# Two gated transformer layers: scores of the second attention in four banks at one place, next rows and queries in halves

### What is the reference?

```python
def _L1_xattn_ref(q, k, v, Wq, bq, Wk, bk, Wv, bv, Wo, bo):
    B, LQ, LKV = (2, 1024, 77)         # 2048 rows of 256 in all, 77 keys
    qh = (q @ Wq + bq).reshape(B, LQ, 16, 16).transpose(0, 2, 1, 3)
    kh = (k @ Wk + bk).reshape(B, LKV, 16, 16).transpose(0, 2, 1, 3)
    vh = (v @ Wv + bv).reshape(B, LKV, 16, 16).transpose(0, 2, 1, 3)
    attn = jax.nn.softmax(jnp.einsum('bhqd,bhkd->bhqk', qh, kh) * 0.25, axis=-1)
    concat = jnp.einsum('bhqk,bhkd->bhqd', attn, vh).transpose(0, 2, 1, 3).reshape(B, LQ, 256)
    return concat @ Wo + bo

x = x + tanh(g_xattn[0]) * attention_0(layernorm(x), ctx)     # one head
x = x + tanh(g_ffn[0])   * ffn_0(layernorm(x))                # fixed point, piecewise GELU
x = x + tanh(g_xattn[1]) * _L1_xattn_ref(layernorm(x), ctx, ctx, ...)
x = x + tanh(g_ffn[1])   * experts(layernorm(x))              # 8 experts, top 2, capacity 512
```

### Which lines change?

The scores move from three banks (2 to 4), three pairs to a bank, to four banks (1 to 4), one for each strip of 32 rows, two pairs to a bank, and all eight pairs are issued at one place. VectorE's and ScalarE's parts go from 12 and 4 heads to 8 and 8. Turned rows, queries and logits then have bank 0 alone, so the next chunk's rows are turned in two halves and projected in two halves, on either side of the values' product. The heads of tile t - 2 are turned beside the last two turns of tile t - 1, and one copy moves both.

```diff
-        SC = PS[:, 2:5, :]
+        SC = PS[:, 1:5, :]
+        T0 = PS[:, 0, :]
...
-            def scores(t, i):
+            def scores(t):
...
-                if i >= 1:
-                    pe.wait_ge(c_scores, 3 * t + i)
-                for pair in score_set(i):
-                    m, strip = divmod(pair, 4)
-                    rows = slice(32 * strip, 32 * strip + 32)
-                    bank, slot = divmod(pair, 3)
-                    o = SC[:, bank, 2 * KEYS * slot:2 * KEYS * slot + 2 * KEYS]
...
-                    ins = pe.matmul(o, qT[rows, m, here], Kpar[rows, m, b, :, :], start=True, stop=True)
+                for m in range(KD):
+                    for strip in range(4):
+                        rows = slice(32 * strip, 32 * strip + 32)
+                        o = SC[:, strip, 2 * KEYS * m:2 * KEYS * (m + 1)].rearrange("p (h k) -> p h k", h=2)
+                        ins = pe.matmul(o, qT[rows, m, here], Kpar[rows, m, b, :, :], start=True, stop=True)
                 ins.then_inc(c_scores, 1)
...
+            def transpose_half(c, k):
+                r = round_of(2, c)
+                if k == 0:
+                    pe.wait_ge(xn_ready, r + 1)
+                    T_free()
+                else:
+                    pe.wait_ge(first_lo, c)
+                for i in range(4):
+                    ins = pe.transpose(T0[:, P * i:P * i + P], xn[:, r % 2, i, P * k:P * k + P], ident[:, :])
+                ins.then_inc(tr_ready if k else first_turned, 1)
...
             for t in range(1, NT + 2):
...
-                    scores(t, 0)
+                    scores(t)
...
                     ins.then_inc(c_trB, 1)
-                if t < NT:
-                    scores(t, 1)
...
                     for q in range(2):
                         ins = turn(s, 8 + q, AT0[:, P * q:P * q + P])
-                    ins.then_inc(c_trA, 1)
+                if t >= 2:
+                    pe.wait_ge(c_conc, t - 1)
+                    if t > NT:
+                        pe.wait_ge(c_copA, 2 * NT)
+                    for k in range(KD):
+                        ins = pe.transpose(AT0[:, P * (2 + k):P * (3 + k)], conc[:, t % 2, P * k:P * k + P], ident[:, :])
+                ins.then_inc(c_trA, 1)
                 if t < NT:
-                    scores(t, 2)
                     if t % 4 == 2 and c + 1 < NC:
-                        transpose_x(round_of(2, c + 1))
+                        transpose_half(c + 1, 0)
                     if t % 4 == 3 and c + 1 < NC:
-                        queries_of(c + 1)
+                        queries_of(c + 1, 0)
...
                             pe.wait_ge(c_copA, 2 * s + 2)
-                            if t >= 2:
-                                turn_heads(t - 2)
...
-                if t > NT:
-                    turn_heads(t - 2)
+                if t % 4 == 3 and c + 1 < NC:
+                    queries_of(c + 1, 1)
                 if t >= 2:
...
                     ins.then_inc(c_wo, 1)
+                if t % 4 == 2 and c + 1 < NC:
+                    transpose_half(c + 1, 1)
```

VectorE's part:

```diff
             def shift(t):
-                dve.wait_ge(c_scores, 3 * t + 2)
+                dve.wait_ge(c_scores, t + 1)
...
-                dve.tensor_reduce(mx[:, 12:16], rest, AX_X, ALU.max, negate=True).then_inc(c_max, 1)
-                dve.wait_ge(c_scores, 3 * t + 3)
...
+                dve.tensor_reduce(tops[0], halves[0], AX_X, ALU.max, negate=True).then_inc(c_max, 1)
+                link(dve.tensor_reduce(tops[1], halves[1], AX_X, ALU.max, negate=True))
+                dve.wait_ge(c_max, t + 1)
+                for m in range(KD):
+                    dve.tensor_tensor(eC[:, t % 2, HH * m:HH * m + HH, :].rearrange("p (b h) k -> p b h k", b=4),
+                                      halves[m], bcast(tops[m].unsqueeze(3), [P, 4, 2, KEYS]),
+                                      ALU.add).then_inc(c_shift, 1)
```

More of the change, by code:

```diff
@@ L184, in flamingo_gated_two_layers @@
         eC = view(0, 2, HEADS, KEYS)
-        eT = view(2464, 2 * KJ, P)
+        eT = view(2464, 8, P)
         qT = view(4096, KD, 512)
         conc = view(6080, 2, D)
-        concT = view(6592, 2, KD, P)
+        tail = view(6592, 2 + KD, P)
+        concT = tail[:, 2:2 + KD, :]
         yC = view(7104, 2, D + NE)
@@ L266, in flamingo_gated_two_layers @@
         slot_sums = PS[:, 7, 0:96]
-        LG = PS[:, 1, 0:4 * NE].rearrange("p (t e) -> p t e", t=4)
-        def score_set(i):
-            return [pair for pair in (i, 3 + i, 6 + i) if pair < HEADS // 2]
+        LG = PS[:, 0, 0:4 * NE].rearrange("p (t e) -> p t e", t=4)
         x_loaded = [sem(f"x_loaded{c}") for c in range(NC)]
@@ L317, in flamingo_gated_two_layers @@
         rest_ready = sem("rest_ready")
+        first_turned = sem("first_turned")
+        first_hi = sem("first_hi")
+        first_lo = sem("first_lo")
         xhi_ready = sem("xhi_ready")
@@ L353, in flamingo_gated_two_layers @@
         c_conc = sem("c_conc")
-        c_ctr = sem("c_ctr")
-        c_ctcopied = sem("c_ctcopied")
         c_wo = sem("c_wo")
@@ L420, in round_used @@
             elif s == 2:
-                eng.wait_ge(q_ready, c + 1)
+                eng.wait_ge(q_ready, KD * (c + 1))
                 eng.wait_ge(lgT_ready, c + 1)
@@ L537, in _ @@
             save(2)
-            sp.wait_ge(c_scores, 3 * NT)
+            sp.wait_ge(c_scores, NT)
             sp.dma_start(b2e_bc, b2.rearrange("e d -> (e d)").partition_broadcast(P)
@@ L689, in x_hi, with x_hi_half @@
                 act.activation(xT_hi[:, r % 2, :, 0:n], T[:, :, 0:n], ACT.Copy).then_inc(xhi_ready, 1)
+            def x_hi_half(c, k):
+                r = round_of(2, c)
+                if k == 0:
+                    act.wait_ge(first_turned, c)
+                    round_used(act, r - 2)
+                else:
+                    act.wait_ge(tr_ready, turns_to(r))
+                act.activation(xT_hi[:, r % 2, k, :], T0, ACT.Copy).then_inc(xhi_ready if k else first_hi, 1)
             def x_rest(r):
@@ L824, in ffn_output, with copy_queries @@
                 act.activation(xn[:, (c + 1) % 2, :, :].bitcast(I32), O, ACT.Copy, scale=256.0).then_inc(o_free, 1)
[L826 to L831, removed]
+            def copy_queries(c, m):
+                act.wait_ge(q_ready, KD * c + m + 1)
+                act.activation(qT[:, m, :], T0 if c else T[:, m, :], ACT.Identity,
+                               bias=biasT[:, BQ1 + m:BQ1 + m + 1]).then_inc(q_copied, 1)
             act.activation(minus_ident, ident[:, :], ACT.Copy, scale=-1.0).then_inc(minus_ready, 1)
@@ L860, in _ @@
                 if g == NB_PAIRS:
-                    copy_queries(0)
+                    for m in range(KD):
+                        copy_queries(0, m)
                 if g >= 1:
@@ L895, in _ @@
                                    ACT.Copy).then_inc(c_copB, 1)
-                    act.wait_ge(c_trA, 2 * s + 2)
-                    n = HK - (KJ - 1) * P
-                    act.activation(eT[0:n, 8:10, :], AT0[0:n, 0:2 * P].rearrange("p (j n) -> p j n", j=2),
+                if t >= 1:
+                    act.wait_ge(c_trA, min(2 * t, 2 * NT + 1))
+                    here = slice(2 if t > NT else 0, 2 if t == 1 else 4)
+                    act.activation(tail[:, here, :], AT0.rearrange("p (j n) -> p j n", j=4)[:, here, :],
                                    ACT.Copy).then_inc(c_copA, 1)
@@ L901, in _ @@
                 if t % 4 == 2 and c + 1 < NC:
-                    x_hi(round_of(2, c + 1))
+                    x_hi_half(c + 1, 0)
                 if t % 4 == 3 and c + 1 < NC:
-                    copy_queries(c + 1)
+                    copy_queries(c + 1, 0)
                 if t in COLUMNS_AT:
                     copy_logits(COLUMNS_AT[t])
-                if t >= 2:
[L908 to L911, removed]
                 if t < NT:
-                    for i, heads in enumerate((slice(0, 12), slice(12, 16))):
+                    for i, heads in enumerate((slice(0, HH), slice(HH, HEADS))):
                         act.wait_ge(c_shift, 2 * t + 1 + i)
@@ L916, in _ @@
                                        ).then_inc(c_exp, 1)
+                    if t % 4 == 2 and c + 1 < NC:
+                        x_hi_half(c + 1, 1)
+                    if t % 4 == 3 and c + 1 < NC:
+                        copy_queries(c + 1, 1)
                     if t == 0:
@@ L1157, in ffn_residual, with x_lo_half @@
                                          op1=ALU.add).then_inc(x2_ready, 1)
+            def x_lo_half(c, k):
+                r = round_of(2, c)
+                if k == 0:
+                    dve.wait_ge(first_hi, c)
+                else:
+                    dve.wait_ge(xhi_ready, turns_to(r) - NC)
+                dve.tensor_tensor(xT_lo[:, r % 2, k, :], T0, xT_hi[:, r % 2, k, :].bitcast(F32),
+                                  ALU.subtract).then_inc(xlo_ready if k else first_lo, 1)
             def shift(t):
```

(83 more changed lines are left out.)

### Where does the old version spend its time?

One profiled execution on the slowest core, in us unless ns is written; L12 is line 12 of the kernel. 1 busy time (PEld: TensorE's weight loads), 2 busy tenths in 40 slices (PEclk: granted clock), 3 DMA queues, 4 the chain that ended last, 5 costly groups with the idle time before them and its releaser, 6 DMA issues.

```text
span 509.3 us, 8629 instructions
## 1 busy us (share of the span) xinstructions
PE 479.0 (94%) x3258; PEld 407.4 (80%) x3258; DVE 383.8 (75%) x771; ACT 258.0 (51%) x396; POOL 147.5 (29%) x123
## 2 busy tenths in 40 slices
PE   6999999999999999999999759999999999999991
PEld 4777789898887777777777528988999998999991
DVE  4799999899998867979778896557667575748441
ACT  2667788776865654555546314344434443444120
POOL 4364100010001202212013127115072827354253
PEclk9999999999999999999999979999999999999997
DMA  6523000000000001210311543035364737372041
GB/s 209 157 83 73 24 2 1 0 1 1 1 2 0 24 19 42 84 54 31 125 42 42 167 134 98 18 72 143 105 137 145 154 105 164 94 168 47 1 42 20
DMA packets 37166, 36.06 MB, mean 71 GB/s; under 512 B 6458, under 2 KB 35974, under 8 KB 36998
## 3 DMA queue, kind: packets, MB, share of 16 engines
q1 hardware_dynamic: 30665, 27.65, 17.6%
q0 software_dynamic: 6144, 7.66, 9.1%
q10 hardware_dynamic: 317, 0.21, 0.1%
HBM read 27.70 MB, written 8.39 MB: 71 GB/s over the span
## 4 chain that ended last, share of the span: by engine, by line
PE 65%; DVE 23%; issue 6%; ACT 3%; DMA 2%; POOL 1%; DVEq 0%; ACTq 0%; POOLq 0%
PE PS L1477 14%; PE PS L1478 14%; PE PS L1479 14%; PE PS L1893 5%; PE PS L1837 4%; PE PS L1750 3%; DVE tmp L1139 3%; DVE tmp L1128 3%; DVE hT_lo L1147 3%; PE PS L1497 3%; PE PS L1902 3%; DVE tmp L1116 1%; DVE xn L995 1%; DVE nmaxC L1170 1%; DVE tmp L1119 1%
## 5 line engine op out<-in xcount | busy, mean ns | idle before, releaser
L1477 PE MATMUL PS<-w_hi,hT_hi 128*128 128x256 f32 x384 | 110.3, 287 | 0.1
L1479 PE MATMUL PS<-w_hi,hT_lo 128*128 128x256 f32 x384 | 108.6, 283 | 0.0
L1478 PE MATMUL PS<-w_lo,hT_hi 128*128 128x256 f32 x384 | 108.6, 283 | 0.0
L939 ACT ACTIVATE tmp<-PS,biasT 128x512 f32<-128x512 f32 (+1 forms) x80 | 43.8, 600 | 111.0 <-PE PS L1479 111.0
L664 POOL DMA_INDIRECT out<-tmp,dst_idx x32 | 55.8, 1744 | 99.5 <-DVE tmp L1433 92.8
L1477 PE MATMUL PS<-xT_hi,w_hi 128*128 128x512 f32 (+1 forms) x224 | 81.1, 362 | 0.4 <-DVE xT_lo L1003 0.4
L1478 PE MATMUL PS<-xT_lo,w_hi 128*128 128x512 f32 (+1 forms) x224 | 80.7, 360 | 0.0
L1479 PE MATMUL PS<-xT_hi,w_lo 128*128 128x512 f32 (+1 forms) x224 | 80.5, 359 | 0.0
L1477 PEld LDWEIGHTS PS<-w_hi,hT_hi 128*128 128x128 f32 x384 | 73.4, 191 | 3.3 <-issue 2.3
L1478 PEld LDWEIGHTS PS<-w_lo,hT_hi 128*128 128x128 f32 x384 | 73.5, 191 | 0.8
L1479 PEld LDWEIGHTS PS<-w_hi,hT_lo 128*128 128x128 f32 x384 | 73.5, 191 | 0.0
(11 more groups left out here) (261 smaller groups left out, 865.8 us busy)
## 6 DMA issues: line engine op xcount, KB each, us to landing
w_raw<-in_L_ffn_w SPq DMA_DIRECT2D x72, 256.0 KB, 3.3
residual<-in_x SPq DMA_DIRECT2D x4, 512.0 KB, 5.5
out<-residual SPq DMA_DIRECT2D x3, 512.0 KB, 4.5
normed_rows<-xn SPq DMA_DIRECT2D x3, 512.0 KB, 2.9
kv<-in_L_ffn_b SPq DMA_DIRECT2D x1, 1024.0 KB, 6.6
tmp<-in_L_xattn_Wq SPq DMA_DIRECT2D x2, 256.0 KB, 5.6
out<-residual SPq DMA_DIRECT2D x2, 256.0 KB, 5.1
normed_rows<-xn SPq DMA_DIRECT2D x2, 256.0 KB, 4.0
```

What stands on the lines that cost most here:

```text
L939: act.activation(gD[:, G % 2, f, 0:P * n], H[:, G % 2, f, 0:P * n], ACT.Gelu, bias=biasT[:, col:col + 1]).then_inc(e_gelu, 1)
L1477: pe.matmul(o, lh, rh, start=start, stop=False, skip_group_check=skip)
L1478: pe.matmul(o, lh, rl, start=False, stop=False, skip_group_check=skip)
L1479: return pe.matmul(o, ll, rh, start=False, stop=stop, skip_group_check=skip)
```

### How fast was the old version?

| what | value |
|---|---|
| time, median of 3 (lowest to highest) | 511.42 us (511.19 to 511.64) |
| span of the profiled execution | 509.3 us |
| TensorE matmul, busy | 479.0 us (94%) |
| TensorE weight load, busy | 407.4 us (80%) |
| VectorE, busy | 383.8 us (75%) |
| ScalarE, busy | 258.0 us (51%) |
| GpSimd, busy | 147.5 us (29%) |
| score matmuls of the second attention run | from 155.1 to 278.1 us |

### What was expected?

TensorE was taken to bound the second attention. Its gain of 0.75 to 0.9 us per tile, some 12 to 14 us over 15 rounds, less a third for VectorE, left 8.5 us: 503.0 us, range 499.0 to 507.5.

### Did it help?

Change in run time: -3.1%.

| | before | after |
|---|---|---|
| time, median | 511.34 us (511.19 to 511.64) | 495.36 us (495.30 to 495.49) |
| ratio of the times | | 0.9687 (0.9675 to 0.9698) |
| span of the profiled execution | 509.3 us | 493.8 us |
| TensorE matmul, busy | 479.0 us | 461.0 us |
| VectorE, busy | 383.8 us | 381.7 us |

The difference lies in the second attention: 15.3 us in the stretch above, 0.8 us ahead of it (the first turn starts at 162.7 against 163.5 us), and the rest of the kernel, routing and experts, takes 219.2 us against 218.6.

A forecast was written before the change was run, and what follows sets the result against it.

The forecast's parts named there:

- TensorE set the pace: Second attention: TensorE is busy 32.46 of 32.80 us in one quarter, VectorE 27.25 us.
- what the burst would cost: Scores of a tile: eight score matmuls in one place over four banks take 0.80 us, against 1.40 for three bursts.
- turns behind a burst cost more: Turns after a burst: 0.59 us for four against 0.44; one group leaving the burst's shadow gives 0.14 us.
- first step: the sum of TensorE's gain: Second attention: TensorE gets 0.75 to 0.9 us shorter per tile, some 12 to 14 us over 15 full rounds.
- turning the heads beside the last turns: Heads' turns leave the middle of the values' product, for a gain of nothing or 0.1 us a tile.
- second step: VectorE's share: Second attention: TensorE and VectorE wait for each other by turns, taking back a third of the gain; 8.5 us remain.
- route to a slower kernel: Bank 0 alone for turned rows, queries, logits: 1 us waits in two rounds of four, scores 1.25 us, about 514 us.

### Why was the prediction right about the direction and wrong about the size?

The forecast was 503.0 us, with a range from 499.0 to 507.5; the kernel took 495.36 us against 511.34.

**Main cause, shown.** The eight pairs of heads are scored in one burst, with one PSUM bank for each strip of 32 rows, where there were three bursts in three banks between the turns. With only the next rows and queries handled in halves the kernel took 510.97 us; with the new scores added to that, 497.59 us. That is 13.4 of the 16.0 us, and TensorE's busy time fell with it from 478.6 to 464.2 us. (VectorE's and ScalarE's parts went from 12 and 4 heads to 8 and 8 in the same step; that was not tried by itself.) The mechanism is in the chain of waits: a burst (a group of score matmuls without other work between them) took 0.46 or 0.47 us whether it had two, three or four pairs, and eight pairs in one take 0.74 us. The work right behind a burst paid 0.09 to 0.20 us, its shadow. Bursts and turns together fell from 2.79 to 1.99 us a round, 12.0 us over 15 rounds, and the third burst's shadow on other work gave 2.4 us more: the 14.4 us of TensorE's time. The Trainium skill, TensorE: Matmul & The Clock Gate, section "The mechanism", has matmuls on different row groups run concurrently, the span being one matmul's duration and about 4 ns for each further tile; the equal lengths for two, three and four pairs agree with that.

**Which half of it matters.** Neither does it alone. Three bursts put at one place in the old banks gave 2.3 us (509.21 us), since each waited for the end of the one before and they grew from 1.40 to 1.68 us. Two bursts of four pairs at two places gave 501.21 us, 5.85 us short of the whole. In the new layout the matmuls that share a bank also share a strip, and the kernel has no semaphore between them. The new layout and the missing semaphores were changed together, and no run parts them. The Trainium skill, TensorEngine Tiling (Array Packing), section "Gotcha 1: PSUM Pressure", says that different row tiles cannot access one bank at the same time; no run here tried it.

**Right: TensorE set the pace, and what the burst would cost.** The prediction put eight pairs in one burst at 0.80 us, measured 0.74; it said that turns behind a burst cost more, and one group of turns did come out of that shadow (0.81 us for six turns, against 0.59 and 0.36). It said that turning the next rows and projecting the queries in halves only moves work: alone that took 510.97 us, ratio 0.9992.

**Wrong, first step: the sum of TensorE's gain.** It was put at 12 to 14 us. TensorE's busy time fell by 18.0 us (479.0 to 461.0), and with VectorE's maxima taken over 8 of the 77 keys in both kernels, so that VectorE seldom held TensorE up, the time fell by 17.5 us (509.01 to 491.47). The sum as written was also loose: its terms, 0.60 us for the burst, 0.14 for the turns and nothing or 0.1 for the heads, make 0.74 to 0.84 us a round, 11.1 to 12.6 us over 15. Two terms were too small. The third burst's shadow was left out, because it fell on the values, queries, turned rows or logits and not on turns: 0.09 to 0.20 us a round (0.43 us for a first matmul of the queries that otherwise takes 0.23), 2.4 us over 15 rounds. And turning the heads beside the last turns was put at "nothing or 0.1" us a tile. It removed a wait of the output projection for the copy of the heads (1.16 us against 0.89). With the heads turned in the old place TensorE was busy for 464.2 us and the kernel took 497.59 us, so this is worth 3.2 us of TensorE's time and 2.2 us in the end.

**Wrong, second step: VectorE's share.** The prediction took back a third of the gain, because a quarter of the stage would then need 29.5 us of TensorE and 27.5 of VectorE in unlike rounds. VectorE did get that full, 27.18 of 28.59 us. It took back about 1.5 us: 16.0 us of gain against the 17.5 with the smaller maxima. TensorE's idle time in the whole stage grew only from 3.43 to 5.62 us: its waits for VectorE's add behind the output projection came to 2.5 us in five places before and to 3.5 us in three after. One reason is in the trace of such a round. There the gain isn't lost: all scores now stand ahead of the wait, and what TensorE does behind it, up to the product with the values, fell from 2.93 to 1.50 us (0.44 us of it only moved to a later place), while VectorE's own stretch stayed at about 5 us (4.93 and 5.21). Why the nearly full VectorE did not make more rounds wait is not shown.

The two steps together, about 4.5 us of gain not counted (17.5 against some 13) and about 3 us taken back too much (some 4.5 against 1.5), are the 7.6 us between forecast and measurement.

The prediction's route to a slower kernel, bank 0 as a bottleneck with waits of 1 us in two rounds of four, did not come about: with the next rows and queries put through bank 0 in halves and nothing else changed, the time stayed the same (510.97 us), and after the whole change TensorE was idle for only 0.92 us in four rounds.

### What carries over to other kernels?

When matmuls on strips of 32 rows are mixed with matmuls on all 128 rows, count the bursts and what stands behind each one, whatever its kind: here turns, values, queries, turned rows and logits all took longer right behind a burst. Try to give each strip a bank of its own, with no semaphore between the matmuls, and to put them in one burst. Here one place in the old banks gave only 2.3 us, and the new banks at two places left 5.9 us. And when a second engine is nearly full, don't take the gain back by its average: look at a round that it ends, and at what the first engine still has to do behind the wait.

### What did the runs show of the hardware?

- A burst of fp32 score matmuls (32 rows, 154 columns, two instructions each) took 0.46, 0.47 and 0.47 us for two, three and four strips, and 0.74 us for eight pairs on four strips: the second four cost 0.27 us.
- Three bursts that wait for each other took 0.50, 0.57 and 0.53 us with 0.04 us between them, longer than the same bursts between turns (0.47, 0.47, 0.46 us).
- The work right behind a burst of 32-row score matmuls took longer: 0.59 us against 0.44 for four turns, 0.43 against 0.23 for a first matmul of the queries, 2.05 against 1.85 for sixteen instructions of the values.
- VectorE at 95% busy in a quarter of the stage (27.18 of 28.59 us) left TensorE idle for only 0.92 us of it.
